# Output projection and own rows added inside the last head pair's phase, expert rows scattered straight to the output

## What was changed

The projection of chunk `tc` becomes a job "O" of the last pair's phase: 12 chunks are spread over its slots after the first query tile, the last four follow the last transpose. VectorE adds each half to the chunk's own x, loaded into one of three buffers, and the sum is stored to `xa_sp`. `w_o` is loaded ahead of block 0's weights; of W2, one quarter of block 0 is loaded there in place of two. Beside `xsort_sp` a table `meta_sp` gets the token number and score of each slot (a number out of range for padding). In the expert stage each block gathers its rows of `xa_sp`, VectorE evicts as score * y + row, and GpSimd scatters the rows to the output by the token numbers. `ysort_sp` and the last pass are gone. The row and b2 loads of the first block, and the splitting of b2, move into attention; the row buffer becomes two.

```diff
+        o0, o1 = tend[28] + LAG + 3, tend[31] + 1
+        its = [("O", tc, dn, a) for tc in range(12) for dn in range(2) for a in range(4)]
+        for i, it in enumerate(its):
+            self.slots[o0 + i * (o1 - o0) // len(its)].items.append(it)
+        for tc in range(12, NCH):
+            self.slots[tend[31] + LAG + 3].items += [("O", tc, dn, a) for dn in range(2) for a in range(4)]
+        for tc in range(NYO):
+            self.slots[u0 + per * (NPAIR - 1) + 2].items.append(("oload", tc))
...
+        self.slots[u0 + per * (NPAIR - 1) + 6].items.append(("xtload",))
+        self.slots[free[2]].items.append(("b2load",))
+        for k in range(B2_STEPS):
+            self.slots[free[6 + ROUTE_STEPS + 2 * k]].items.append(("b2",))
...
+        for tc in range(NCH):
+            its = self.slots[end_slot[("O", tc, 1)]].items
+            i = its.index(("O", tc, 1, 3)) + 1
+            its[i:i] = [("ostore", tc)] + ([("oload", tc + NYO)] if tc + NYO < NCH else [])
...
+                        elif it[0] == "mscatter":
+                            w.wait_ge(s_slot, 1)
+                            w.wait_ge(s_mf, 16)
+                            for ch in range(NCH):
+                                g_.indirect_dma_start(
+                                    meta_sp[:, :], IndirectOffsetOnAxis(slot_i[:, ch:ch + 1], 0),
+                                    mt[:, ch, :], None).then_inc(s_ms, 16)
...
+                g_.dma_start(WOB, w_o_in).then_inc(s_wol, 16)
...
-                for q in range(2):
-                    for h in range(2):
-                        g_.indirect_dma_start(W2S[q][:, h * 4096:(h + 1) * 4096], None, w2q[:, :],
-                                              IndirectOffsetOnAxis(wh32[h][:, q * NB:q * NB + 1], 0),
-                                              bounds_check=last_half, oob_is_err=False).then_inc(s_gw2[q][h], 16)
+                for h in range(2):
+                    g_.indirect_dma_start(W2S[0][:, h * 4096:(h + 1) * 4096], None, w2q[:, :],
+                                          IndirectOffsetOnAxis(wh32[h][:, 0:1], 0),
+                                          bounds_check=last_half, oob_is_err=False).then_inc(s_gw2[0][h], 16)
...
+                        elif it[0] == "xtload":
+                            for i in range(4):
+                                w.wait_ge(s_xsc[i], 16 * (NCH // 4))
+                            sy.dma_start(xsr0[:], xsort_sp[0:128, :]).then_inc(s_xt[0], 16)
+                        elif it[0] == "oload":
+                            tc = it[1]
+                            w.wait_ge(s_qk, P.per * (NPAIR - 1))
+                            w.wait_ge(s_pj, P.fin[P.use_last[NG * (NPAIR - 1) - 1]] + 1)
+                            if tc >= NYO:
+                                w.wait_ge(s_os[tc % NYO], 16 * (tc // NYO))
+                            sy.dma_start(YO[tc % NYO], own_rows(x_str, tc)).then_inc(s_ox[tc % NYO], 16)
+                        elif it[0] == "ostore":
+                            tc = it[1]
+                            w.wait_ge(s_pjev, P.nth[("O", tc, 1)])
+                            sy.dma_start(xa_sp[tc * 128:(tc + 1) * 128, :], YO[tc % NYO]).then_inc(s_os[tc % NYO], 16)
...
+                    elif kind == "O":
+                        w.wait_ge(s_wol, 16)
+                        w.wait_ge(s_pjev, P.nth[("T", NPAIR - 1, p // 4)])
+                        for cd in (2 * a, 2 * a + 1):
+                            ins = t.matmul(ps[:], OT[:, cd * TOWN + p * 128:cd * TOWN + (p + 1) * 128],
+                                           WOB[:, cd * D + g * 512:cd * D + (g + 1) * 512],
+                                           start=(cd == 0), stop=(cd == 7))
...
+                        w.wait_ge(s_ox[p % NYO], 16 * (p // NYO + 1))
+                        yo = YO[p % NYO][:, g * 512:(g + 1) * 512]
+                        ins = v.tensor_tensor(yo, yo, ps[:], ALU.add)
...
+                for b in range(1, NB):
+                    if b >= 2:
+                        sy.wait_ge(s_xtp, b - 1)
+                    sy.dma_start(xsr[b % 2][:], xsort_sp[128 * b:128 * (b + 1), :]).then_inc(s_xt[b % 2], 16)
...
+                def attn_rows(b):
+                    if b >= 2:
+                        g_.wait_ge(s_ost[b % 2], 16 * (b // 2))
+                    g_.indirect_dma_start(ysv[b % 2], None, xa_sp[:, :],
+                                          IndirectOffsetOnAxis(meta[:, b, 0:1], 0),
+                                          bounds_check=last_own, oob_is_err=False).then_inc(s_xg[b % 2], 16)
+
+                def rows_out(b):
+                    g_.wait_ge(s_yev, b + 1)
+                    g_.indirect_dma_start(out_t[:, :], IndirectOffsetOnAxis(meta[:, b, 0:1], 0),
+                                          ysv[b % 2], None,
+                                          bounds_check=last_own, oob_is_err=False).then_inc(s_ost[b % 2], 16)
...
+                bias1(0)
+                for q in range(1, 4):
+                    layer2(0, q)
+                g_.wait_ge(s_ml, 16)
+                for i in range(NYO):
+                    g_.wait_ge(s_os[i], 16 * len(range(i, NCH, NYO)))
+                attn_rows(0)
+                bias1(1)
+                for b in range(NB):
+                    if b + 1 < NB:
+                        layer1(b + 1, 0)
+                        layer1(b + 1, 1)
+                        layer2(b + 1, 0)
+                        attn_rows(b + 1)
+                        layer1(b + 1, 2)
+                        layer2(b + 1, 1)
+                        layer1(b + 1, 3)
+                        layer2(b + 1, 2)
+                        layer2(b + 1, 3)
+                    rows_out(b)
+                    if b + 2 < NB:
+                        bias1(b + 2)
...
-                t.wait_ge(s_wol, 16)
-                t.wait_ge(s_silu, 32 * NB)
-                for tc in range(NCH):
-                    if tc >= 3:
-                        t.wait_ge(s_fin, tc - 2)
-                    for cd in range(8):
-                        for dn in range(2):
-                            ins = t.matmul(PW[tc % 3][dn][:],
-                                           OT[:, cd * TOWN + tc * 128:cd * TOWN + (tc + 1) * 128],
-                                           wob[:, cd * D + dn * 512:cd * D + (dn + 1) * 512],
-                                           start=(cd == 0), stop=(cd == 7))
-                    ins.then_inc(s_wom, 1)
...
+                v.wait_ge(s_os[2], 16 * len(range(2, NCH, NYO)))
...
-                    v.tensor_copy(ysv[b % 2], ps_y[:]).then_inc(s_yev, 1)
...
+                    v.wait_ge(s_xg[b % 2], 16 * (b // 2 + 1))
+                    v.scalar_tensor_tensor(ysv[b % 2], ps_y[:], score[:, b, 1:2], ysv[b % 2],
+                                           ALU.mult, ALU.add).then_inc(s_yev, 1)
...
-                def y_plus_x(tc):
-                    v.wait_ge(s_yg[tc % 4], 16 * (tc // 4 + 1))
-                    v.wait_ge(s_xo[tc % 4], 16 * (tc // 4 + 1))
-                    if tc >= 4:
-                        v.wait_ge(s_ost[tc % 4], 16 * (tc // 4))
-                    v.scalar_tensor_tensor(OU[tc % 4], YG[tc % 4], sc16[:, tc:tc + 1], XO[tc % 4],
-                                           ALU.mult, ALU.add).then_inc(s_yx, 1)
-
-                for tc in range(NCH):
-                    y_plus_x(tc)
-                    v.wait_ge(s_yx, tc + 1)
-                    v.wait_ge(s_wom, tc + 1)
-                    for dn in range(2):
-                        ins = v.tensor_tensor(OU[tc % 4][:, dn * 512:(dn + 1) * 512],
-                                              OU[tc % 4][:, dn * 512:(dn + 1) * 512], PW[tc % 3][dn][:], ALU.add)
-                    ins.then_inc(s_fin, 1)
```

More of the change, by code:

```diff
@@ L33 @@
 RTF_J, RTF_B, RTF_P, RTF_E = 0, 128, 128 + 8 * NB, 128 + 8 * NB + 4
-RTF_N = RTF_E + 128
+RTF_T = RTF_E + 128
+RTF_N = RTF_T + 16
+NO_ROW = 65536.0
+NYO = 3
 B2_STEPS = 8
@@ L275, in _build @@
     idb = E(nc.sbuf_tensor("mid", [128, 128], BF16))
+    meta = E(nc.sbuf_tensor("mmeta", [128, NB, 2], I32))
+    xsr0 = E(nc.sbuf_tensor("mxr0", [128, D], BF16))
+    b2s = E(nc.sbuf_tensor("mb2s", [3 * NE, D], BF16))
+    b2c = E(nc.sbuf_tensor("mb2c", [3 * NE, 4], F32))
     pool = E(nc.sbuf_tensor("pool", [128, 53504], BF16))
@@ L298, in _build @@
     s_xsc = [sem(f"s_xscatter{i}") for i in range(4)]
+    s_xt = [sem(f"s_xt{i}") for i in range(2)]
+    s_os = [sem(f"s_attn_rows_stored{i}") for i in range(NYO)]
+    s_b2 = sem("s_b2_parts")
+    s_ml = sem("s_meta_loaded")
     s_cast = [sem(f"s_weight_cast{i}") for i in range(4)]
@@ L342, in _build @@
         bif = Ea(nc.sbuf_tensor("abif", [128, NB], F32))
+        minit = Ea(nc.sbuf_tensor("aminit", [128, 2 * NB], I32))
+        mt = Ea(nc.sbuf_tensor("amt", [128, NCH, 2], I32))
         ps_s = [Ea(nc.psum_tensor(f"pss{i}", [128, 1024], F32)) for i in range(2)]
@@ L387, in _build @@
         s_xch = [sem(f"s_xchunk{i}") for i in range(4)]
```

(95 more changed lines are left out.)

54 lines of the change are left out of this document (13 added, 41 removed).

## What the kernel has to compute

```python
xn = _layernorm(x)                                  # x: (2, 8192, 1024) f32
qkv = xn @ w_qkv                                    # 16 heads of 64
scores = q @ k.T / sqrt(1024)                       # causal over 8192 keys
attn = softmax(scores) @ v
a = attn @ w_o                                      # output projection, 1024 x 1024
# mixture of experts on rms-normalised xn, top 1 of 8 experts, width 4096
top1_idx, top1_score = argmax(softmax(xr @ gate_w.T)), max(softmax(xr @ gate_w.T))
ye = silu(xr @ W1[e] + b1[e]) @ W2[e] + b2[e]       # for e = top1_idx of the token
out = x + a + ye * top1_score
```

## Where the time went without the edit

| | before |
|---|---|
| time, median of 3 | 2593.02 us |
| profiled execution, its own time | 2595.78 us |
| its span (slowest core, 3) | 2594.2 us; cores 2531.0 to 2594.2 |
| PE, ACT, DVE, POOL busy | 84%, 56%, 27%, 15% of the span |
| DMA | 436.90 MB, mean 168 GB/s |
| chain that ended last, DMA `mw<-w2q,mwh` | 13% of the span |
| the same chain, PE L1001 (W1), PE L1021 (W2) | 10%, 8% |
| exponentials, L634 | 1,120, mean 1010 ns |

### Its profile

The page is one execution under the profiler, slowest core; times in us unless marked ns, Lnnn a source line. Parts: engine busy times, 40 slices in busy tenths (PEclk is TensorE's granted clock), DMA queues, the critical chain, the costliest instruction groups (busy, mean ns, idle before and its releaser), DMA issues. The chain is left out here.

```text
span 2594.2 us, 67264 instructions; the slowest of 8 cores (2531.0 to 2594.2 us)
## 1 busy us (share of the span) xinstructions
PE 2187.2 (84%) x26536; PEld 1463.0 (56%) x26536; DVE 700.3 (27%) x1795; ACT 1456.8 (56%) x1989; POOL 400.2 (15%) x472
## 2 busy tenths in 40 slices
PE   2768888888998999999999886988779778779997
PEld 2555655555665656666666544755446555556653
DVE  3446515445435313232242212000000000000006
ACT  3556787676776877888888897322223222223320
POOL 0000000000000210000000101333223223223321
PEclk9889999999999999999999998999889989889998
DMA  6545599988776999887777432298885898872119
GB/s 170 166 152 179 149 160 161 211 210 193 177 165 162 229 197 184 166 186 169 178 174 168 151 75 41 61 242 210 214 190 150 199 225 233 200 152 49 32 53 353
DMA packets 111830, 436.90 MB, mean 168 GB/s; under 512 B 36128, under 2 KB 36880, under 8 KB 84776
## 3 DMA queue, kind: packets, MB, share of 16 engines
q0 software_dynamic: 63792, 222.80, 44.3%
q1 hardware_dynamic: 47736, 209.80, 25.7%
HBM read 900.91 MB, written 118.75 MB: 393 GB/s over the span
## 5 line engine op out<-in xcount | busy, mean ns | idle before, releaser
L634 ACT ACTIVATE apt<-pss 128x1024 bf16<-128x1024 f32 (+1 forms) x1120 | 1096.4, 1010 | 293.9 <-PE pss L511 239.0
L1072 ACT ACTIVATE mhs<-mph,mb 128x128 bf16<-128x128 f32 x736 | 247.5, 368 | 648.5 <-PE mph L1001 586.7
L1001 PE MATMUL mph<-mxt,pool 128*128 128x128 bf16 x5888 | 385.8, 228 | 72.7 <-ACT mhs L1072 46.9
L1001 PEld LDWEIGHTS mph<-mxt,pool 128*128 128x128 bf16 x5888 | 365.2, 103 | 104.2 <-issue 88.6
L564 PE MATMUL psj<-pool 128*128 128x128 bf16 x4096 | 315.2, 226 | 46.2 <-ACT pool L655 24.0
L556 PE MATMUL psj<-pool 128*128 128x512 bf16 x1024 | 297.4, 389 | 34.2 <-DVE pool L698 11.2
L564 PEld LDWEIGHTS psj<-pool 128*128 128x128 bf16 x4096 | 243.6, 101 | 132.4 <-issue 131.6
L398 POOL DMA_DIRECT2D w1qb<-w1q x128 | 68.1, 532 | 1246.6 <-PE pso L530 1246.3
L530 PE MATMUL pso<-avp,apt 128*128 128x65 bf16 x4352 | 230.3, 195 | 20.6 <-issue 11.8
L1021 PE MATMUL mpy<-mw,mhs 128*128 128x512 bf16 x736 | 189.6, 417 | 67.0 <-DMA mw<-w2q,mwh 64.0
L511 PE MATMUL pss<-aqt,akt 64*128 64x512 bf16 (+3 forms) x1280 | 218.7, 357 | 29.7 <-ACT apt L634 28.9
(11 more groups left out here) (125 smaller groups left out, 1518.8 us busy)
## 6 DMA issues: line engine op xcount, KB each, us to landing
pool<-xnt_sp SPq DMA_DIRECT2D x96, 1024.0 KB, 8.6
w1qb<-w1q POOLq DMA_DIRECT2D x128, 512.0 KB, 8.5
pool<-x_str SPq DMA_DIRECT2D x96, 512.0 KB, 4.6
xnt_sp<-pool SPq DMA_DIRECT2D x16, 1024.0 KB, 7.1
ysort_sp<-pool SPq DMA_DIRECT2D x23, 512.0 KB
out<-pool SPq DMA_DIRECT2D x16, 512.0 KB
pool<-wp POOLq DMA_DIRECT2D x8, 768.0 KB, 16.4
xsort_sp<-OT SPq DMA_DIRECT2D x23, 256.0 KB, 9.3
```

Of the source, the lines that this page charges most:

```text
L634: s.activation(PT[u % NPT][:].rearrange("p (h q) -> p h q", h=2)[:, :, 0:n], ps_s[u % 2][:].rearrange("p (h q) -> p h q", h=2)[:, :, 0:n], ...
L1001: ins = t.matmul(ps_h[nh % 4][:, 0:128], w1s[q][:, dc * 1024 + ffc * 128:dc * 1024 + ffc * 128 + 128], xsT[b % 2][:, dc * 128:(dc + 1) * 128],
L1072: s.activation(hsl[q][:, ffc * 128:(ffc + 1) * 128], ps_h[nh % 4][:, 0:128], AF.Silu, bias=b1blk[b % 2][:, q * 8 + ffc:q * 8 + ffc + 1]).t ...
```

## Forecast, written ahead of the run

It took exponentials to bound the last head pair, load waits the gap before the experts, and the last pass the end. Sum: -71 + 20 + 4 + 6 = -41 us, giving 2,552 us, range 2,522 to 2,580.

## On the chip

The edit cost 2.7% of the run time.

The kernel became slower. The median of four runs is 2679.45 us (2655.38 to 2713.39), against 2592.68 us before; the ratio is 1.0268, with a 95% interval of 1.0208 to 1.0327. The forecast was 2,552 us. The ratios leave out executions in which one half of the chip ran at a lower clock and those over 1.5% above the fastest of their kernel; the profiled executions after the change and with four buffers are of the second kind, through cores 4 to 7 alone and at an unchanged clock (0.932 to 0.936 on them after the change, 0.930 to 0.936 on cores 0 to 3), so the stages are read from cores 0 to 3 first.

The account below looks back on a forecast made before the run.

Parts of the forecast that it names:

- The last pass goes, 71 us given back: At the kernel's end, 78 us after the last expert matmul go, about 7 us stay for one combine and store.
- The projection delays the first expert matmul by 20 us: Last head pair to experts: 55 us of projection matmuls, partly in idle time, start the first expert matmul about 20 us later.
- The 19 us that the last four chunks were to fill: Between attention and first expert matmul: TensorE's wait for bias and row loads, until 1624.28, about filled by 14 us of chunks.
- 39.61 us for 45 exponentials: Last head pair's stretch: ScalarE's busy time over 40 us, 0.89 us per exponential, taken to show that exponentials bound.
- One quarter less of W2 ahead costs 3 to 5 us: First expert block: one quarter of the second expert matrix loaded ahead instead of two, so it may wait 3 to 5 us.
- The gathers and scatters cost 5 to 8 us in the expert stage: Expert stage: a 512 KB gather per block on the weight queue, 5 to 8 us over blocks loading a new expert.
- The strongest way to the other side: Gathers and scatters delay 23 blocks' weights, 50 us; projection stalls exponentials 35 us; near 2,605 us; no chance of its own.

## Looking back

### Why the prediction was wrong

The forecast was 41 us faster. The kernel is 2.7% slower (1.0268, 1.0208 to 1.0327).

**The main cause.** In the expert stage the gather of a block's attention rows waits, with two row buffers, for the scatter two blocks back. That scatter is issued on GpSimd's queue behind the weights of a new expert (8 MB of W1 in bf16 and 16 MB of W2 in f32) and lands only when they have: on core 3 one issued at 1869.67 us ended the gather's wait at 1926.99. GpSimd stands 316 us in seven such waits there and then has some ten issues to make up at 1.26 us each. With two more row buffers and nothing else changed the ratio to the kernel before fell from 1.0268 to 1.0016 (0.9988 to 1.0045), so the wait is worth about 65 us. With two buffers kept and the store issued by SyncE on its own queue the ratio was 0.9963 (0.9930 to 0.9995).

How the wait turns into lost time is shown for cores 0 to 3. Where only one block lies between two new experts, GpSimd's lateness passes on to the next weights: on core 3 the first of them are issued 11 to 12 us after an eviction instead of 5 to 7, and those blocks took 66.3 us, the two others 58.1. Over all seven blocks with a new expert core 3 took 54.6 us a block before, 64.0 with the change and 57.4 with four buffers. Cores 4 to 7, which set the time, lost it elsewhere: their blocks with a new expert took 50.9 us (54.6 before), the fifteen others 38.2 instead of 29.7, and 33.1 with four buffers. That they gain from the two remedies is measured; by what path they lose is not shown.

The time to landing of that scatter on core 3, by the DMA view (median us in the last column), beside the longest wait for it, 48.7 us:

```profile
out<-pool,mmeta POOLq DMA_INDIRECT x23, 3.5
```

It is short when nothing lies ahead of it. The Trainium skill, in the page DMA: Bandwidth & Descriptors, section Two DMAs through the same engine are not ordered, says that within one queue of one DMA engine descriptors start in order. This trace agrees, with landings of the same transfer from 3.5 us to some 57 (1869.67 to 1926.99).

**Point by point.**

- *The last pass goes, 71 us given back.* Right: from the last eviction to the end 79.3 us became 10.9 on cores 0 to 3, which is 68 us.
- *The projection delays the first expert matmul by 20 us.* Too small: from the start of the last pair's phase to the first W1 matmul 145.1 us became 170.2 on cores 0 to 3, 25 us more, and 136.7 became 170.9 on cores 4 to 7, 34 us more. One reading under it was wrong: the first W1 matmul before the change was at 1611.7 us and not at 1624.28, where only a piece of the chain began. The 19 us that the last four chunks were to fill were two waits for rows, 6.1 and 6.3 us, with 64 W1 matmuls between them; only the first, 7 us with the turn of the rows, lay ahead of the first expert matmul. The last four chunks took 16.2 us on TensorE and not 14. (39.61 us for 45 exponentials is 0.88 us each and not 0.89; nothing hangs on it.)
- *One quarter less of W2 ahead costs 3 to 5 us.* Right in size, if nearer the top: TensorE waited 5.4 us for W2 in core 3's first block, where before it had waited none. The 38.5 us to the first eviction became 43.9, but other waits in it changed too, so that this difference matches in part by luck.
- *The gathers and scatters cost 5 to 8 us in the expert stage.* This step failed. The stage grew by 32 us on cores 0 to 3 and by 102 us on cores 4 to 7. They were costed as bytes, and even the bytes cost more: with four buffers the stage took 838.8 us on cores 0 to 3, with neither gathers nor scatters and the projection still in attention 823.1, a difference of 16 us (two other kernels with four buffers took 839.0 and 844.6). The other 44 us on these cores (882.6 less 838.8) are the order: a buffer freed by a transfer at the tail of a full queue, and an issuer that can do nothing else meanwhile. The stage grew by less than the 60 us of both parts because it is without the row transfers 27 us shorter than before the change (823.1 against 850.4), and no run separates the cause of that. The strongest way to the other side named the mechanism in half, gathers and scatters that delay the weights, ending near 2,605 us, and gave it too little weight; it was put on all 23 blocks, while on cores 0 to 3 it acts only where an expert changes.
- *Nothing else in attention changes.* This step was missing from the sum and should have been a term. The table of token numbers and scores is written by 16 scatters as 2,048 entries of 8 bytes and read back as 2,944. In the 20 us from 840 us the DMA engines were busy 1.05 of the time for 101 GB/s, where before they moved 226 at 0.96, and TensorE worked 12.1 us instead of 19.9. The fourth pair's phase, where this happens, took 211 us on cores 0 to 3 instead of 184, and the last pair's phase began 46 us later. With the table's traffic moved to the end of attention it began at 1476 instead of 1507 us and the stall at 840 us was gone. The Trainium skill, in the page DMA: Bandwidth & Descriptors, section Specifications, gives 512 B as the least transfer for full rate. The trace agrees in kind, with half the rate in those 20 us and 5,520 more packets under 512 B on the page, of which 3,616 are gone in the kernel without the table's traffic.
- *The halves of the chip are alike.* Taken for granted, and false here. In the runs that the ratio counts cores 4 to 7 ended at 2635 to 2661 us and cores 0 to 3 at 2570 to 2613, and the slowest core is the metric. With four buffers cores 4 to 7 ended at most 21 us behind in the eight runs that its ratio counts, and 38 to 44 us behind in three others. The trace shows gaps in the hand-over between ScalarE and TensorE on cores 4 to 7, 63 to 108 us of them on each after the change and none on cores 0 to 3. Some lie where GpSimd issues back to back, but with the store on SyncE's queue, where GpSimd has no such backlog, core 5 still had 60 us of them with one of 13.4 us. What causes them, and why only one half of the chip has them, stays open.

**What is settled and what is not.** That the wait for the scatter costs about 65 us is shown by two different edits; but in their profiled executions the last pair's phase also begins 11 to 17 us earlier than with the change, though neither edit touches attention, so the stages of one execution cannot be read closer than that. The two costs do not simply add in the time: with the table moved alone the ratio stayed at 1.0261, since cores 4 to 7 lost in the last pair's phase (195 us instead of 171) most of what they had gained ahead of it; with four buffers and no table traffic at all, which sends the rows to wrong places and empties seven blocks, it fell to 0.9929 (0.9891 to 0.9968), about 18 us of gain. That is less than half of the 41 us forecast. The later start of the last pair's phase, 1480 us in that run against 1463 in another with the same work in attention, is not explained.

### What to carry to other kernels

Before a transfer is put on a queue, ask what lies ahead of it when it is issued and who waits for it to land: a small store behind megabytes of prefetch holds its buffer for the whole prefetch, and if the queue's issuer is the one that waits, it then comes late with everything else. Here two more buffers, or the store on another queue, were worth far more than the bytes suggest. Count small descriptors as a cost of their own, wherever they are put: a table of 16 KB in 8-byte entries cost some 20 to 30 us of a stage that shares the DMA engines.

### What the hardware showed that was not expected

- A stretch of skipped indirect loads, which move nothing, still takes GpSimd 1.26 us each (0.99 and 0.27 between), so ten of them in a row are 12.6 us of lateness.
- ScalarE and TensorE of cores 4 to 7 had long gaps in a hand-over whose gap is otherwise some 0.5 us, up to 11.0 us with the change. On core 7 ScalarE's waits of that kind came to 108.1 us from 1690 to 2600 us, with only the table moved to 85.7 us and with four buffers to 7.8 us. They fall together with GpSimd's rows of issues on that core, but not on core 5 with the store on SyncE's queue (60.2 us), so the issues are not shown to be their cause.
- The last pass took 79.1 us without matmuls and 79.3 us with them on cores 0 to 3: it was held by its transfers, and moving the matmuls alone gave nothing back at the end.
